# The second cross-attention: keys of batch 1 normed earlier, scaled on GpSimd and turned by head groups; scores in three fp32r products

### Which function is being tuned?

```python
# four stages, each added to x through tanh of a gate
x = x + tanh(g_xattn[0]) * L0_xattn(layernorm(x), ctx, ...)
x = x + tanh(g_ffn[0]) * L0_ffn(layernorm(x), ...)          # 4 experts, top 2
x = x + tanh(g_xattn[1]) * L1_xattn(ctx, layernorm(x), ...) # the change acts here
x = x + tanh(g_ffn[1]) * L1_ffn(layernorm(x), ...)          # 8 experts and a shared one

def L1_xattn(x, latents, mask, ...):   # x: 64 context rows, latents: 256 rows, 8 heads of 64
    x = layer_norm(x, ln_x_w, ln_x_b)
    latents = layer_norm(latents, ln_l_w, ln_l_b)
    q = latents @ Wq
    k, v = split(concatenate([x, latents], axis=1) @ Wkv)   # 320 keys
    q = l2norm(heads(q)) * q_scale
    k = l2norm(heads(k)) * k_scale
    sim = einsum('bhid,bhjd->bhij', q, k) * 8.0
    sim = where(full_mask, sim, -max)
    out = einsum('bhij,bhjd->bhid', softmax(sim), v)
    return layer_norm(out @ Wo, ln_o_w, ln_o_b)
```

### Which lines change?

The turned queries and keys are kept as a high part (rounded to fp32r by ScalarE) and a low part (what is left, by VectorE), and every score is the sum of three fp32r products instead of one plain product. The queries' turned tiles hold one batch at a time. The norms come in three parts instead of two: all of batch 0, the keys of batch 1 (slot 0), the queries of batch 1 (slot 2). The keys of batch 1 are scaled by GpSimd, between the scalings of the probabilities of slot 2's two query tiles, instead of by VectorE. The turns of batch 1 go by pairs of head groups, keys and queries together, in slots 1 and 2. The scores of slot 4 are made within slot 2, all scores but those of the first two slots' first tiles use banks 0 and 1, and the second reciprocals of a slot come after the first masked maximum of the next. An odd projection moves from slot 1 to slot 0.

```diff
@@ -287,12 +287,13 @@
         kc32, vc32 = (sb(n, [P, INNER], scope=scope_c) for n in ("kc32", "vc32"))
         lat32 = sb("lat32", [P, TOK], scope=scope_c)
         kv_hi, kv_lo = (sb(n, [P, TOK], F32R, scope=scope_c) for n in ("kv_hi", "kv_lo"))
-        q32, k32, v32 = (sb(n, [P, TILES, INNER], scope=scope_c) for n in ("q32", "k32", "v32"))
+        q32, k32 = (sb(n, [P, 2, INNER], scope=scope_c) for n in ("q32", "k32"))
+        v32 = sb("v32", [P, TILES, INNER], scope=scope_c)
+        qc_hi, qc_lo = (sb(n, [P, 4, NT], F32R, scope=scope_c) for n in ("qc_hi", "qc_lo"))
         sq = sb("sq", [P, 2, INNER], scope=scope_c)
         ss = sb("ss", [P, 2 * TILES + 1, H1], scope=scope_c)
         rqb = sb("rqb", [P, 3, (2 * TILES + 1) * H1], scope=scope_c)
-        qcT = sb("qcT", [P, NB, 4, NT], scope=scope_c)
-        kcT = sb("kcT", [P, NB, 4, KEYS], scope=scope_c)
+        kc_hi, kc_lo = (sb(n, [P, NB, 4, KEYS], F32R, scope=scope_c) for n in ("kc_hi", "kc_lo"))
         sc = sb("sc", [P, 3, 4, KEYS], scope=scope_c)
         smalls = [sb(f"small{i}", [P, 4, 4], scope=scope_c) for i in range(3)]
         pcT = sb("pcT", [P, 2, 3, 512], scope=scope_c)
...
@@ -391,9 +392,9 @@
         START_BANK = dict(zip(START, (5, 2, 6, 4, 6, 1, 4, 6, 0, 5)))
         RAMP = [("p", "v", 1)]
 
-        BESIDE_SLOT = {0: ([], [("p", "k", 2), ("p", "k", 3)], []),
-                       1: ([], [("p", "q", 2), ("p", "q", 3)], [("tq", 1, 0), ("tq", 1, 2)]),
-                       2: ([], [("p", "v", 2), ("p", "v", 3)], [("tk", 1, 0), ("tk", 1, 2)]),
+        BESIDE_SLOT = {0: ([], [("p", "k", 2), ("p", "k", 3), ("p", "q", 2)], []),
+                       1: ([], [("p", "q", 3)], [("tk", 1, 0), ("tq", 1, 0)]),
+                       2: ([], [("p", "v", 2), ("p", "v", 3)], [("tk", 1, 2), ("tq", 1, 2)]),
                        4: ([], [("o", 0, 0)], [])}
 
         EARLY = [("p", "k", 2)]
@@ -444,6 +445,8 @@
 
             return [slice(0, NT), slice(NT, TOK)] if u == L.units - 1 else [slice(0, TOK)]
 
+        NORMS = ((1, 5), (7, 9), (5, 7))
+
         def sum_at(kind, t):
 
             return 1 + 4 * (t // 2) + 2 * (kind == "k") + t % 2
@@ -454,7 +457,7 @@
         PT_BANKS = (2, 3, 7)
         N_BANKS, L_BANKS = (7, 3), (1, 3)
 
-        SCORE_BANKS = {(m, t): {(0, 1): (2, 7), (1, 0): (4, 3), (4, 1): (5, 6), (5, 1): (5, 6)}.get((m, t), (0, 1)) for m in range(SLOTS) for t in range(2)}
+        SCORE_BANKS = {(m, t): {(0, 0): (2, 7), (1, 0): (4, 3)}.get((m, t), (0, 1)) for m in range(SLOTS) for t in range(2)}
 
         LAST_PT_BANKS = (0, 1, 7)
 
@@ -537,6 +540,17 @@
                     p = sc[:, m % 3, it, :]
                     ins_ = pool.tensor_tensor(p, p, smalls[m % 3][:, 3, it:it + 1].to_broadcast([P, KEYS]), ALU.mult)
                 ins_.then_inc(c_pn, 1)
+
+            def second_keys():
+
+                pool.wait_ge(c_rq, 2)
+                pool.wait_ge(c_qk, KEPT.index(("p", "k", 3)) + 1)
+                for t in (2, 3):
+                    keys = k32[:, t - 2, :].rearrange("p (h c) -> p h c", c=C1)
+                    at = sum_at("k", t) * H1
+                    ins_ = pool.tensor_tensor(keys, keys, rqb[:, 1, at:at + H1].unsqueeze(2).to_broadcast([P, H1, C1]),
+                                              ALU.mult)
+                ins_.then_inc(c_kn, 1)
 
             def w0_lo_part(u):
                 pool.wait_ge(w0_hi_made, u + 1)
@@ -609,6 +623,8 @@
             for m in range(SLOTS):
                 for t in range(2):
                     p_normed(m, t)
+                    if (m, t) == (2, 0):
+                        second_keys()
                 if m == SLOTS - 1:
                     pool.wait_ge(r_given, 6)
                     inverse_root(rs[:, 1, 0:2], c_mv[:, :, 1], 2, 11).then_inc(r_made, 1)
@@ -891,7 +907,7 @@
                     for k in (0, 1):
                         for t in range(2):
                             mm = pe.transpose(to[:, k * NT + t * P:k * NT + (t + 1) * P],
-                                              from_[:, 2 * b + t, (c + k) * P:(c + k + 1) * P], eye[:, :])
+                                              from_[:, t, (c + k) * P:(c + k + 1) * P], eye[:, :])
                 mm.then_inc(c_turned, 1)
 
             def c_out(b, groups):
@@ -905,21 +921,25 @@
             def c_scores(m, t):
 
                 b, g = divmod(m, 4)
-                pe.wait_ge(c_tq, TQ.index(("tq", b, g // 2 * 2)) + 1)
-                pe.wait_ge(c_tk, TK.index(("tk", b, g // 2 * 2)) + 1)
+                queries, keys = TQ.index(("tq", b, g // 2 * 2)) + 1, TK.index(("tk", b, g // 2 * 2)) + 1
+                pe.wait_ge(c_th, max(TURNS.index((kind, b, g // 2 * 2)) for kind in ("tq", "tk")) + 1)
                 if m < AHEAD:
                     if (m, t) == (1, 0):
                         pe.wait_ge(c_lat, 1)
                     if (m, t) == (1, 1):
-                        pe.wait_ge(c_sm, 2)
-                elif (m, t) == (4, 1):
-                    pe.wait_ge(c_tk, len(TK))
+                        pe.wait_ge(c_sm, 4)
                 else:
-                    pe.wait_ge(c_sm, {(5, 0): 18, (5, 1): 20, (6, 0): 22}.get((m, t), 4 * m + 2 * t))
-                for half in range(2):
-                    part = slice(64 * half, 64 * half + 64)
-                    pe.matmul(bank[SCORE_BANKS[m, t][half]][:, 0:KEYS], qcT[part, b, g, t * P:(t + 1) * P], kcT[part, b, g, :],
-                              start=True, stop=True).then_inc(c_s, 1)
+                    pe.wait_ge(c_sm, 4 * m + 2 * t)
+                for n, (q, k) in enumerate(((qc_hi, kc_hi), (qc_lo, kc_hi), (qc_hi, kc_lo))):
+                    if n == 1:
+                        pe.wait_ge(c_tq, queries)
+                        pe.wait_ge(c_tk, keys)
+                    for half in range(2):
+                        part = slice(64 * half, 64 * half + 64)
+                        mm = pe.matmul(bank[SCORE_BANKS[m, t][half]][:, 0:KEYS], q[part, g, t * P:(t + 1) * P],
+                                       k[part, b, g, :], start=(n == 0), stop=(n == 2))
+                        if n == 2:
+                            mm.then_inc(c_s, 1)
 
             def c_turn_p(m, kt):
 
@@ -994,19 +1014,19 @@
                     first, second, third = beside(m)
                     for w in first:
                         c_work(w)
-                    if m + AHEAD < SLOTS and m not in (2, 3):
+                    if m + AHEAD < SLOTS and m != 2:
                         c_scores(m + AHEAD, 0)
                     for kt in range(3) if m < SLOTS - 1 else (2,):
                         c_turn_p(m, kt)
                     if m == SLOTS - 2:
                         c_turn_p(m + 1, 0)
                         c_turn_p(m + 1, 1)
+                    if m == 2:
+                        c_scores(4, 0)
                     for w in second:
                         if w not in EARLY:
                             c_work(w)
-                    if m == 3:
-                        c_scores(5, 0)
-                    elif m + AHEAD < SLOTS and m != 2:
+                    if m + AHEAD < SLOTS and m != 2:
                         c_scores(m + AHEAD, 1)
                     if m == SLOTS - 1:
                         pe.wait_ge(c_o, SLOTS - 2)
@@ -1015,13 +1035,10 @@
                     c_values(m)
                     if m == SLOTS - 1:
                         c_out(1, (2,))
+                    if m == 2:
+                        c_scores(4, 1)
                     for w in third:
                         c_work(w)
-                    if m == 2:
-                        c_scores(4, 0)
-                        c_scores(4, 1)
-                    if m == 3:
-                        c_scores(5, 1)
                 pe.wait_ge(S_OF[L1.name].rows, 1)
                 turn_half(L1, 0)
                 pe.wait_ge(c_o, SLOTS)
@@ -1172,15 +1189,15 @@
 
             def inverse_root(to, log, v, add, at, count, mul=1.0):
 
-                act.activation(log, v, ACT.Ln, scale=mul, bias=add).then_inc(c_logs, 1)
-                act.wait_ge(c_logs, at)
+                act.activation(log, v, ACT.Ln, scale=mul, bias=add).then_inc(c_roots, 1)
+                act.wait_ge(c_roots, at)
                 act.activation(to, log, ACT.Exp, scale=-0.5).then_inc(count, 1)
 
             def c_norms(b):
 
-                n0, n1 = (H1, 5 * H1) if b == 0 else (5 * H1, 9 * H1)
+                n0, n1 = (n * H1 for n in NORMS[b])
                 act.wait_ge(c_floor, b + 2)
-                inverse_root(rqb[:, 1, n0:n1], rqb[:, 2, n0:n1], rqb[:, 0, n0:n1], 0.0, 3 + b, c_rq)
+                inverse_root(rqb[:, 1, n0:n1], rqb[:, 2, n0:n1], rqb[:, 0, n0:n1], 0.0, 5 + b, c_rq)
 
             def c_inputs(b):
                 part = slice(b * NT, (b + 1) * NT)
@@ -1204,7 +1221,7 @@
                     if kind == "v":
                         act.copy(v32[:, t, :], from_[:, :]).then_inc(c_v, 1)
                         return
```

(138 more changed lines are left out.)

### What does the profiler show before the change?

How to read it: one execution, slowest core, us unless ns; L and a number is a source line. 1 busy time by engine, 2 the same in 40 slices (tenths; PEclk the granted TensorE clock), 3 DMA queues, 4 the chain that set the end, 5 groups by cost and what they waited for, 6 DMA issues and landing times.

```text
span 207.5 us, 3090 instructions; the slowest of 8 cores (206.4 to 207.5 us)
## 1 busy us (share of the span) xinstructions
PE 178.2 (86%) x955; PEld 129.8 (63%) x955; DVE 132.1 (64%) x347; ACT 130.0 (63%) x291; POOL 127.7 (62%) x144
## 2 busy tenths in 40 slices
PE   1379798889999796999979889799869999999983
PEld 1256676568887465654665465557747788888861
DVE  3459538676566958377873667575588556666562
ACT  3069638999766568698995878841366454454451
POOL 0569974699589746069864499952024955656640
PEclk9995899999999997899999999999999999999999
DMA  5999999500000000000000000000000000000001
GB/s 117 278 272 327 321 322 331 229 0 0 5 0 0 0 3 2 0 2 0 0 3 0 0 0 3 0 2 3 0 0 0 2 3 0 0 0 0 3 0 52
DMA packets 4994, 11.82 MB, mean 57 GB/s; under 512 B 497, under 2 KB 2290, under 8 KB 4850
## 3 DMA queue, kind: packets, MB, share of 16 engines
q1 hardware_dynamic: 4258, 10.07, 15.2%
q0 software_dynamic: 144, 1.18, 1.7%
q10 hardware_dynamic: 576, 0.38, 1.1%
HBM read 11.36 MB, written 0.26 MB: 56 GB/s over the span
## 4 chain that ended last, share of the span: by engine, by line
PE 46%; ACT 16%; DVE 14%; POOL 12%; issue 6%; DMA 2%; POOLq 1%; ACTq 0%; DVEq 0%
PE bank L761 16%; PE bank L773 10%; ACT sc L1234 6%; POOL w_lo L507 4%; DVE sc L1655 4%; POOL h_lo L530 4%; PE bank L954 3%; PE bank L632 3%; DMA first<-in_first 2%; PE bank L745 2%; PE bank L870 2%; ACT sq L1196 2%; PE bank L837 2%; DVE small L1659 2%; PE bank L893 2%
## 5 line engine op out<-in xcount | busy, mean ns | idle before, releaser
L530 POOL TENSOR_TENSOR h_lo<-h,h_hi 128x512 fp32r<-128x512 f32 x38 | 48.7, 1294 | 32.1 <-ACT h_hi L1131 32.0
L507 POOL TENSOR_TENSOR w_lo<-w_raw,w_hi 128x384 fp32r<-128x384 f32 (+1 forms) x40 | 40.5, 1035 | 10.1 <-DVE g L1509 2.9
L1121 ACT ACTIVATE act_t<-bank 128x512 f32<-128x512 f32 (+2 forms) x42 | 23.9, 578 | 25.3 <-PE bank L761 25.3
L1523 DVE TENSOR_TENSOR h<-act_t,bank 128x512 f32<-128x512 f32 x36 | 24.6, 686 | 22.6 <-ACT act_t L1121 22.4
L538 POOL TENSOR_TENSOR sc<-sc,small 128x320 f32<-128x320 f32 x32 | 22.5, 724 | 16.0 <-DVE small L1666 15.6
L1131 ACT CAST h_hi<-h 128x512 fp32r<-128x512 f32 (+2 forms) x42 | 24.7, 595 | 4.3 <-DVE h L1520 2.0
L761 PE MATMUL bank<-xs_hi,w_hi 128*128 128x512 f32 (+1 forms) x68 | 26.9, 396 | 0.0
L761 PE MATMUL bank<-xs_lo,w_hi 128*128 128x512 f32 (+1 forms) x68 | 26.7, 393 | 0.0
L761 PE MATMUL bank<-xs_hi,w_lo 128*128 128x512 f32 (+1 forms) x68 | 26.7, 393 | 0.0
L1534 DVE TENSOR_TENSOR h<-h,bank 128x512 f32<-128x512 f32 x36 | 24.2, 685 | 2.9
L1234 ACT ACTIVATE sc<-sc,small,rqb 128x320 f32<-128x320 f32 x32 | 20.7, 648 | 6.2 <-DVE small L1659 6.1
(11 more groups left out here) (220 smaller groups left out, 345.4 us busy)
## 6 DMA issues: line engine op xcount, KB each, us to landing
w_raw<-in_w SPq DMA_DIRECT2D x7, 576.0 KB, 19.1
w_raw<-in_w SPq DMA_DIRECT2D x8, 384.0 KB, 8.0
sel<-in_sel POOLq DMA_DIRECT2D x1, 1152.0 KB, 12.3
wa_raw<-in_wa SPq DMA_DIRECT2D x2, 384.0 KB, 10.4
w_raw<-in_w SPq DMA_DIRECT2D x1, 573.0 KB, 23.6
x_res<-in_x SPq DMA_DIRECT2D x2, 128.0 KB, 5.3
wA<-in_wA SPq DMA_DIRECT2D x1, 256.0 KB, 3.0
wo<-in_wo SPq DMA_DIRECT2D x1, 256.0 KB, 10.1
```

Of the source, the lines that this page charges most:

```text
L507: return pool.tensor_tensor(lo[:, at:at + width], raw[:, at:at + width], hi[:, at:at + width].bitcast(F32), ALU.subtract)
L530: pool.tensor_tensor(h_lo[0:w, u % HS_BUFS, :], h32[0:w, u % H_BUFS, :], h_hi[0:w, u % HS_BUFS, :].bitcast(F32), ALU.subtract).then_inc(S. ...
L1121: act.activation(act_t[0:w, u % 2, part], a_bank(u)[0:w, part], ACT.Silu).then_inc(S.silu, 1)
L1523: ins_ = dve.tensor_tensor(h, a, b, ALU.mult)
```

### What were the times without the change?

| what | value |
|---|---|
| time, median of 3 runs | 209.58 us (209.29 to 209.88) |
| time of the profiled execution | 209.44 us |
| its span, slowest core | 207.5 us (cores 206.4 to 207.5) |
| busy PE, DVE, ACT, POOL | 178.2, 132.1, 130.0, 127.7 us |
| granted TensorE clock, slowest core | 0.974 |
| chain that ended last, by engine | PE 46%, ACT 16%, DVE 14%, POOL 12% |

### What was expected?

It took the chain to run mostly over VectorE and ScalarE, with TensorE not far behind and limiting the gain. Its terms, -2.5 - 1.5 + 1.4 + 0.3 = -2.3 us, gave 207.3 us, range 205.2 to 209.7 us.

### What happened to the run time?

New time over old: 1.0425, so slower.

The changed kernel takes 218.89 us (216.77 to 219.61, 4 runs) against 209.52 us before: a ratio of 1.0425 (95% interval 1.0385 to 1.0465), 9.4 us slower. The profiled execution took 216.77 us; its slowest core, core 6, has a span of 214.9 us, while the other seven lie between 210.3 and 211.8 us (before: 206.4 to 207.5 us). In the other three executions the slowest core had 217.6, 217.8 and 216.5 us, each at a mean clock of 0.967 to 0.971; one, four and six cores had spans above 215 us in them. The execution that was profiled is thus the fastest of the four, and its profile shows the second loss at its smallest. So there are two losses: about 4 us on every core, and 4 us or more again on some.

What follows compares the result with a forecast made beforehand.

Steps and rivals of the forecast that it cites:

- The first masked maximum later by 1.4 us: Start of second cross-attention: VectorE's first masked maximum stands behind two low parts and a latents' low half; 1.4 us lost.
- The other low parts mostly hidden, 0.3 us: VectorE, second cross-attention: the remaining low parts replace the key scaling and are mostly hidden; 0.3 us lost.
- The early keys and the reordered reciprocals, -2.5 us: Second batch's first scores start before the hole, masked maxima needn't await earlier exponentials; 2.5 of 5.9 us gained, TensorE limiting.
- Six products for one plain score, -1.5 us: TensorE scores: six fp32r products take 0.43 to 0.86 us against 0.74 us plain; over 16 pairs 1.5 us less.
- The named way to a slower time: Products don't overlap, TensorE paces every slot; 1.9 and 1.4 us outweigh 2.5 us: 210.4 us; slower given 0.18.

### Why was the prediction wrong?

It said 207.3 us, 2.3 us faster, from four terms, and put slower at 0.18. Measured were 218.9 us, 9.4 us slower. The main cause is the low parts that the three products need from VectorE: they delay the first masked maximum and open a hole in TensorE's work, a wait of 2.5 us, and a lower clock of TensorE follows such holes. With plain scores and no low parts in the otherwise changed kernel the time was 211.0 us, 7.9 us less. The second part of the cause, the clock, was taken out by itself: with the two long holes, this one and one of 2.3 us at the end of the stage, filled by products that nobody reads, and all else as changed, the time was 213.7 us. So 5.2 of the 9.4 us are the lower clock and 4.2 us the longer schedule.

The schedule is told below by one distance, from the first scores of the stage to the start of a slot's values (the products of probabilities and values), on a core at full clock. To slot 7's values it was 52.5 us before and 55.9 us after the change.

**The first masked maximum later by 1.4 us: right in size, by other terms.** On core 1 it starts at 87.88 instead of 86.24 us, 1.6 us later, and slot 0's values came 12.2 us after the first scores instead of 10.5 us, and 10.6 us with plain scores. The prediction counted two low parts and a low half of the latents. That half stood there before as well, and the low parts ahead are four of 128x512 and two of 128x256, about 3.3 us; 1.7 us of them fell into time in which VectorE had waited for the scores before. That the size came out is partly luck. Moving two masked maxima ahead of low parts made the 12.2 us 13.1 us, so the one other order that was tried did not save it.

**The other low parts mostly hidden, 0.3 us: wrong in size.** This is the step that failed on every core. With plain scores the distance to slot 7's values is 3.6 us shorter; the start is 1.6 us of that, so the other low parts cost about 2.0 us and not 0.3 us. I compared VectorE's busy time, where new low parts replace the old scaling of keys, and not its order. A low part can't start before ScalarE has made the high part, and ScalarE came to it late, behind exponentials. On the slowest core VectorE waited 2.2 us for the high keys, which were ready at 117.25 us, and then made two low parts before it came to a masked maximum of slot 5 at 118.6 us, though those low parts are needed only by the scores of slot 6, which TensorE makes two slots ahead, in slot 4. As all these scores share one pair of banks, TensorE could not make the next ones, and stood still for 2.5 us. With the two low parts moved behind slot 5's two masked maxima (214.4 us) TensorE's longest wait there was 1.15 us and the distance to slot 3's values 1.5 us shorter; of the 4.4 us by which that distance had grown, the rest is the 1.7 us of the start and smaller delays in slots 1 and 2. Whether a second pair of banks would have covered the hole, no run shows.

**The early keys and the reordered reciprocals, -2.5 us: wrong.** The first scores of batch 1 did come earlier, at 109.4 us on the chain instead of 112.4 us. With plain scores, though, where nothing of the low parts is in the way, slot 3's values came 31.7 us after the first scores against 31.2 us before, slot 5's at 42.7 against 43.8 us, and slot 7's at 52.3 against 52.5 us. The time before these scores was not won but split up: the second query tile's scores wait for two projections and slot 2's values, and the third for the single pair of banks. The 1.1 us won by slot 5 were given back at the end. There GpSimd makes two low weight parts (2.0 us) between the probabilities of slots 6 and 7, in both kernels. It ended its last scaling 48.1 us after the first scores with plain scores and 48.2 us before the change, so TensorE, which came earlier, waited 2.3 us instead of 1.3 us.

**Six products for one plain score, -1.5 us: the rate right, the gain not on the path.** The halves of the rows overlap, and the second and third pair of products cost 0.14 us each. But the first costs more: the scores of one query tile hold TensorE for 0.64 us instead of 0.74 us, and where two query tiles followed each other before the change, they took 1.28 us together, so the same. That is under 1 us over the 16 tiles, on an engine with holes of 2.5 us. The named way to a slower time, products one behind the other and TensorE pacing every slot, for 210.4 us, was not what happened.

**The clock: no term at all.** Before the change TensorE's longest wait behind the first scores of this stage was 1.3 us. After it there were one of 2.5 and one of 2.3 us on all eight cores, and after the first of them one core was granted 0.56 of the clock for 6 us: most of it at 1.2 GHz, where eight products of the values take 1.69 instead of 1.08 us. That core lost 3.1 us behind the first hole and 1.5 us behind the second. Which cores are late differs from execution to execution (core 6, core 4 and twice core 5 were the slowest), but the metric is the slowest of eight. In the profiled execution seven cores had spans of 210.3 to 211.8 us and one 214.9 us. Filled holes brought all to 210.6 to 211.8 us at the same distance of 55.9 us. The Trainium skill describes this in "TensorE: Matmul & The Clock Gate" (Part 1: The HAM clock gate (the "warmup" mystery)): the clock is gated by how busy the engine has recently been. The traces agree in that the one fall came behind a stretch with 3.33 of 6 us busy and did not come where the hole was filled (5.05 to 5.83 of 6 us), but seven cores with 3.34 to 4.37 of 6 us did not fall.

**What stays open.** The last 1.5 us between plain scores in the new order and the kernel before go with a lower clock at the end of the stage: seven of eight cores had 0.67 to 0.72 from 132 to 138 us, around the end of the hole of 2.3 us, and 53.8 to 54.9 us to slot 7's values, where the one core at full clock had 52.3 us. That hole was not filled with plain scores in place, so the tie is argued from the run with later low parts, where filling it took 2.1 us off. Why the clock fell behind this hole on seven cores there, on two with the low parts later and on one of the changed kernel, in one profiled execution each, no run shows.

### What carries over to other kernels?

When work is moved onto an engine, look for the instruction that stands behind it in its order and for who waits on that one, not for the engine's busy share: 1.3 us of low parts ahead of a masked maximum, and the 2.2 us that they themselves had to wait, opened a hole of 2.5 us. On a kernel like this one, whose time is the slowest of eight cores, count a hole of TensorE of 2.3 or 2.5 us twice, once as waiting and once as the work behind it that may run at half the clock (3.1 and 1.5 us here). Filling such a hole with products that nobody reads is a cheap test of what the clock costs, and it must be sized from the trace: filling that was 2.0 and 1.4 us too long for its two holes cost 2.9 us against one that fitted.

### What did the runs show of the hardware?

- A fallen clock cost next to nothing where TensorE did not set the pace. Cores 0 and 7 of the changed kernel had 0.74 and 0.82 from 102 to 108 us, where ScalarE is the busy one on them (6.00 and 5.97 of 6 us). They reached slot 7's values 56.0 and 56.2 us after the first scores, against 55.9 us at full clock, and had spans of 210.9 and 211.8 us like their neighbours.
- The same hole on eight cores was followed by a lower clock on one of them in the profiled execution, and the filled kernels were the steadier ones: 0.15 and 0.9 us between their shortest and longest times, 2.8 us for the changed kernel.
- GpSimd scaled 128x512 keys in 1.04 us apiece (2.0 us busy for two), VectorE the same keys before in 1.345 us by the groups' mean (2.6 us for two).
